# Second attention reordered within a tile, and the weight sums of setup split over two engines

### What is the reference?

```python
x = x + tanh(g_xattn[0]) * L0_xattn(layernorm(x), ctx)      # windowed attention over the features
x = x + tanh(g_ffn[0])   * L0_ffn(layernorm(x), ...)        # ternary weights
x = x + tanh(g_xattn[1]) * L1_xattn(layernorm(x), ctx, ctx) # grouped-query attention
x = x + tanh(g_ffn[1])   * L1_ffn(layernorm(x), ...)        # weights from codebooks

def bitlinear(x, w, scale):                # L0_ffn: w_gate, w_up (1376 x 512), w_down (512 x 1376)
    w_mean = mean(abs(w))                  # over the whole weight
    w_q = clip(round(w / (w_mean + EPS)), -1, 1)
    return einsum('...i,oi->...o', x, w_q * w_mean * scale)

def L1_xattn(query, key, value):           # 32 query heads, 8 key heads, head size 16
    Q, K, V = query @ Wq + bq, key @ Wk + bk, value @ Wv + bv
    w = softmax((Q @ K.T) * 16 ** -0.5)    # per batch and head, 64 x 64
    return (w @ V).reshape(B, S, 512) @ Wo + bo
```

### Which lines change?

In the second attention TensorE's body is reordered. The turning of x for tile `it+1` moves from the head of the next body into the middle of this one, q's first half goes ahead of the turned context, the scores of tile `it-1` go ahead of the K and V projections, and the row scores go ahead of the output. ScalarE takes the exponentials before the copy of K. VectorE normalizes the next x ahead of the reciprocal, multiplies y by the reciprocal right behind it, spreads K (and rounds K and q) before it spreads V, and copies the turned x between the two batches' maxima. In setup gate and up are loaded in two halves; VectorE sums the second half of each, and ScalarE the first half and the rest of 96 rows. The two sets of norm statistics become one set used twice.

```diff
 # setup: load, ScalarE, TensorE, VectorE
-            sp.dma_start(dst[:, 0:FJ - 1, :], src[0:(FJ - 1) * P, :]...).then_inc(self.loaded[w][0], 16)
-            sp.dma_start(dst[0:FR, FJ - 1, :], src[(FJ - 1) * P:FF, :]).then_inc(self.loaded[w][0], 16)
+            half = (FJ - 1) // 2
+            for n in range(2):
+                rows = slice(n * half, n * half + half)
+                sp.dma_start(dst[:, rows, :], src[n * half * P:(n + 1) * half * P, :]...).then_inc(self.loaded[w][n], 16)
+            sp.dma_start(dst[0:FR, FJ - 1, :], src[(FJ - 1) * P:FF, :]).then_inc(self.loaded[w][1], 16)
...
-            abs_sums(0)
+            abs_sums(0, (0, 2))
...
-            abs_sums(1)
+            abs_sums(1, (0, 2))
...
-                pe.wait_ge(abs_summed, sum(len(p) for p in summed[:w + 1]))
+                pe.wait_ge(abs_summed, (2, 4, 8)[w])
+                if w < 2:
+                    pe.wait_ge(vector_summed, w + 1)
...
+            def second_half_sum(w):
+                rows, at, cols = parts[w][1]
+                dve.wait_ge(rw.loaded[w][1], 32)
+                dve.tensor_reduce(sums[0:rows, w, 1:2], raw[w][0:rows, at:at + cols], AX.X, ALU.add,
+                                  apply_absolute_value=True).then_inc(vector_summed, 1)
...
+            second_half_sum(0)
             make_ternary(0)
+            second_half_sum(1)
             make_ternary(1)
...
 # second attention: TensorE
+            def turn_x(t, u):
+                pe.wait_ge(xn_ready, t + 1)
+                if not (isinstance(t, int) and t == 0):
+                    pe.wait_ge(q_copied, t)
+                for k in range(KD):
+                    mm = pe.transpose(pX[:, k, :], xn[:, u, k * P:(k + 1) * P], sh.ident[:, :])
+                mm.then_inc(x_turned, 1)
+
             def body(it, a, live, past):
                 o = 1 - a
-                if live(0):
-                    pe.wait_ge(xn_ready, it + 1)
-                    if past(0, 1):
-                        pe.wait_ge(q_copied, it)
-                    for k in range(KD):
-                        mm = pe.transpose(pX[:, k, :], xn[:, a, k * P:(k + 1) * P], sh.ident[:, :])
-                    mm.then_inc(x_turned, 1)
...
                 if live(0):
+                    pe.wait_ge(xT_copied, it + 1)
+                    if not past(0, 1):
+                        pe.wait_ge(wq_sorted, KD)
+                    project_q((0, 1))
                     pe.wait_ge(ctx_loaded[a], 16 * (it - a) + 32)
...
                     mm.then_inc(turned, 1)
-                    pe.wait_ge(xT_copied, it + 1)
-                    if not past(0, 1):
-                        pe.wait_ge(wq_sorted, KD)
-                    project_q((0, 1))
+                if live(-1):
+                    pe.wait_ge(max_copied, it)
+                    scores(it - 1, o, 0)
+                if live(0):
                     pe.wait_ge(cT_copied, it + 1)
...
                     mm.then_inc(kv_done, 1)
-                if live(-1):
-                    pe.wait_ge(max_copied, it)
-                    scores(it - 1, o, 0)
-                if live(0):
                     project_q((2, 3)).then_inc(q_done, 1)
...
                     scores(it - 1, o, 1)
+                if live(0):
+                    pe.wait_ge(k_rounded, it + 1)
+                    pe.wait_ge(q_rounded, it + 1)
+                    if past(0, 1):
+                        pe.wait_ge(max_copied, it)
+                    row_scores(it, 0, 0)
+                    row_scores(it, 0, 1)
+                if live(1):
+                    turn_x(it + 1, o)
                 if live(-2):
...
-                    project_out(it - 2, 0, 3)
-                if live(0):
-                    pe.wait_ge(k_rounded, it + 1)
-                    pe.wait_ge(q_rounded, it + 1)
-                    if past(0, 1):
-                        pe.wait_ge(max_copied, it)
-                    row_scores(it, 0, 0)
-                    row_scores(it, 0, 1)
-                if live(-2):
-                    project_out(it - 2, 3, 6)
+                    project_out(it - 2, 0, 6)
...
+            turn_x(0, 0)
             over_tiles(pe, body, 0, 2)
 # second attention: ScalarE
+                if live(-1):
+                    exp(it - 1, 0, 0)
+                    exp(it - 1, 0, 1)
+                if live(0):
                     act.wait_ge(kv_done, it + 1)
                     if past(0, 1):
                         act.wait_ge(k_spread, it)
                     act.activation(KT[:, :, :]..., pC[:, 0, :], ACT.Identity, bias=bk[:, :]).then_inc(k_copied, 1)
-                if live(-1):
-                    exp(it - 1, 0, 0)
-                    exp(it - 1, 0, 1)
-                if live(0):
                     act.wait_ge(q_done, it + 1)
 # second attention: VectorE
-                if live(0) and past(0, 1):
-                    dve.wait_ge(x_turned, it + 1)
-                    dve.tensor_copy(xT[:, :, :], pX[:, :, :]).then_inc(xT_copied, 1)
...
+                if live(1):
+                    normalize(it + 1, o)
                 if live(-2):
...
                     dve.reciprocal(rec[:, :, :, :], den[:, :, :, :]).then_inc(inverted, 1)
+                    dve.wait_ge(inverted, it - 1)
+                    if past(-2, 1):
+                        dve.wait_ge(y_low, it - 2)
+                    dve.tensor_tensor(yT..., yraw[:, :, :, :], rec[:, :, :, :], ALU.mult).then_inc(normed, 1)
                 if live(0):
                     dve.wait_ge(k_copied, it + 1)
-                    for b in range(BPT):
...
-                            v = dve.tensor_tensor(dst, src, bias, ALU.add)
-                    v.then_inc(v_spread, 1)
                     for q in range(KP):
...
                                     QT[:, a, :, :, :]...).then_inc(q_rounded, 1)
+                    for b in range(BPT):
...
+                            v = dve.tensor_tensor(dst, src, bias, ALU.add)
+                    v.then_inc(v_spread, 1)
                 if live(-2):
                     dve.wait_ge(y_high, it - 1)
...
-                if live(1):
-                    normalize(it + 1, o)
                 if live(0):
                     for b in range(BPT):
...
                             dve.tensor_reduce(nmax[:, gp, b, :], pM[gp][:, :, :], AX.X, ALU.max, negate=True).then_inc(maxed, 1)
+                        if b == 0 and live(1):
+                            dve.wait_ge(x_turned, it + 2)
+                            dve.tensor_copy(xT[:, :, :], pX[:, :, :]).then_inc(xT_copied, 1)
```

More of the change, by code:

```diff
@@ L69, in __init__ @@
         self.gate, self.up, self.down = sb("raw_gate", [P, FJ, D]), sb("raw_up", [P, FJ, D]), sb("raw_down", [P, KD, FF])
-        self.loaded = [[c.enter_context(nc.semaphore(f"w0_raw_loaded{w}_{k}")) for k in range(1 if w < 2 else KD)] for w in range(3)]
+        self.loaded = [[c.enter_context(nc.semaphore(f"w0_raw_loaded{w}_{k}")) for k in range(2 if w < 2 else KD)] for w in range(3)]
     def load(self, sp, io, w):
@@ L74, in load @@
             dst, src = (self.gate, self.up)[w], io[("L0_ffn_w_gate", "L0_ffn_w_up")[w]]
-            sp.dma_start(dst[:, 0:FJ - 1, :], src[0:(FJ - 1) * P, :].rearrange("(j p) k -> p j k", p=P)).then_inc(self.loaded[w][0], 16)
-            sp.dma_start(dst[0:FR, FJ - 1, :], src[(FJ - 1) * P:FF, :]).then_inc(self.loaded[w][0], 16)
+            half = (FJ - 1) // 2
+            for n in range(2):
+                rows = slice(n * half, n * half + half)
+                sp.dma_start(dst[:, rows, :], src[n * half * P:(n + 1) * half * P, :].rearrange("(j p) k -> p j k", p=P)).then_inc(self.loaded[w][n], 16)
+            sp.dma_start(dst[0:FR, FJ - 1, :], src[(FJ - 1) * P:FF, :]).then_inc(self.loaded[w][1], 16)
         else:
@@ L107, in prepare @@
         stat_ready, aggregated, std_ready, step = sem("stat_ready"), sem("aggregated"), sem("std_ready"), sem("vector_step")
-        abs_summed, totals, scaled, ternary = sem("abs_summed"), sem("totals"), sem("scaled"), sem("ternary")
+        abs_summed, vector_summed, totals, scaled, ternary = sem("abs_summed"), sem("vector_summed"), sem("totals"), sem("scaled"), sem("ternary")
         transposed, copied_act, copied_dve, gates = sem("transposed"), sem("copied_act"), sem("copied_dve"), sem("gates")
         block = c.enter_context(nc.Block())
-        whole = [(P, 0, (FJ - 1) * D), (FR, (FJ - 1) * D, D)]
-        summed = [whole, whole, [(P, o * FF, FF) for o in range(KD)]]
         HALF = (FJ - 1) // 2
         by_rows = [(P, 0, HALF * D), (P, HALF * D, HALF * D), (FR, (FJ - 1) * D, D)]
-        parts = [by_rows, by_rows, summed[2]]
+        parts = [by_rows, by_rows, [(P, o * FF, FF) for o in range(KD)]]
         first_part = [0, 3, 6, 10]
@@ L182, in _, with abs_sums @@
             n = 0
-            def abs_sums(w, ks=None):
+            def abs_sums(w, ks):
                 nonlocal n
-                for k, (rows, at, cols) in enumerate(summed[w]):
-                    if ks is None or k in ks:
```

(79 more changed lines are left out.)

### Where does the old version spend its time?

How to read it: one execution, slowest core, us unless ns; L and a number is a source line. 1 busy time by engine, 2 the same in 40 slices (tenths; PEclk the granted TensorE clock), 3 DMA queues, 4 the chain that set the end, 5 groups by cost and what they waited for, 6 DMA issues and landing times. The chain is left out here.

```text
span 910.5 us, 17687 instructions
## 1 busy us (share of the span) xinstructions
PE 793.5 (87%) x6401; PEld 584.7 (64%) x6416; DVE 721.3 (79%) x1418; ACT 591.4 (65%) x1149; POOL 109.1 (12%) x121
## 2 busy tenths in 40 slices
PE   0358999999999997599999868999999999859997
PEld 0246777677777666255555457777777787637876
DVE  6477688788888888689999788888788788855678
ACT  0886687878787779487888535666756756644420
POOL 5005422332233222000000010000000000000000
PEclk9959999999999998799999969999999999987999
DMA  8700000000000000410000070000000000000004
GB/s 308 274 1 24 13 16 22 12 12 23 12 12 12 12 1 2 119 24 1 0 0 0 1 143 19 12 24 13 12 23 12 12 23 1 1 1 1 1 4 181
DMA packets 20143, 31.45 MB, mean 35 GB/s; under 512 B 5184, under 2 KB 6336, under 8 KB 20096
## 3 DMA queue, kind: packets, MB, share of 16 engines
q1 hardware_dynamic: 19600, 30.76, 11.4%
q10 hardware_dynamic: 336, 0.07, 0.0%
q0 software_dynamic: 160, 0.00, 0.0%
HBM read 26.63 MB, written 4.19 MB: 34 GB/s over the span
## 5 line engine op out<-in xcount | busy, mean ns | idle before, releaser
L595 PE MATMUL a_pM<-a_KM,a_QD 128*128 128x192 f32 x512 | 113.8, 345 | 1.8 <-PEq L89 1.1
L781 DVE TENSOR_REDUCE a_nmax<-a_pM 128x8 fp32r<-128x384 f32 x128 | 69.4, 543 | 56.8 <-PE a_pM L597 56.6
L582 POOL TENSOR_TENSOR a_VM<-a_vT,ones 32x544 f32<-32x544 f32 x64 | 87.3, 1363 | 189.0 <-PE a_pY L620 125.1
L620 PEld LDWEIGHTS a_pY<-a_ET,a_VM 128*64 128x64 f32 x2176 | 73.4, 139 | 49.3 <-issue 46.0
L595 PEld LDWEIGHTS a_pM<-a_KM,a_QD 128*128 128x128 f32 x512 | 81.8, 189 | 15.6 <-issue 8.9
L671 ACT ACTIVATE a_E<-a_pM 128x384 f32<-128x384 f32 x128 | 63.0, 493 | 40.2 <-PE a_pM L604 39.3
L620 PE MATMUL a_pY<-a_ET,a_VM 128*64 128x48 f32 (+2 forms) x2176 | 86.4, 227 | 2.2 <-ACT a_yraw L696 2.2
L789 DVE STREAM_TRANSPOSE a_ET<-a_E 128x1024 f32<-128x1024 f32 x64 | 78.2, 1223 | 1.2 <-ACT a_E L671 1.2
L1218 PE MATMUL a_pX<-a_xT,a_wq 128*128 128x128 f32 x512 | 68.9, 290 | 0.9 <-DVE a_xT L1407 0.9
L1218 PEld LDWEIGHTS a_pX<-a_xT,a_wq 128*128 128x128 f32 x512 | 62.9, 200 | 5.3 <-DVE a_xT L1407 2.1
L1467 DVE TENSOR_REDUCE a_nmax<-a_pM 128x8 f32<-128x512 f32 x64 | 41.2, 686 | 28.7 <-PE a_pM L1222 28.7
(11 more groups left out here) (310 smaller groups left out, 1743.6 us busy)
## 6 DMA issues: line engine op xcount, KB each, us to landing
a_ctx<-in_ctx SPq DMA_DIRECT2D x32, 256.0 KB
x<-in_x SPq DMA_DIRECT2D x4, 1024.0 KB, 9.4
out<-x SPq DMA_DIRECT2D x16, 256.0 KB, 2.0
w_raw_down<-in_L_ffn_w_down SPq DMA_DIRECT2D x4, 688.0 KB, 14.6
w_raw_gate<-in_L_ffn_w_gate SPq DMA_DIRECT2D x1, 2560.0 KB, 18.9
w_raw_up<-in_L_ffn_w_up SPq DMA_DIRECT2D x1, 2560.0 KB, 17.5
f0w<-in_L_ffn_codes SPq DMA_DIRECT2D x4, 512.0 KB, 9.5
a_wq_in<-in_L_xattn_Wq SPq DMA_DIRECT2D x1, 1024.0 KB, 5.5
```

The lines of the kernel that those rows point to most:

```text
L582: pool.tensor_tensor(VM[rows, a, :, :, 0, n, :], vT[rows, :, :, :], ones, ALU.mult).then_inc(spread, 1)
L595: pe.matmul(p[:, i, :, :], QD[:, a, t, :, :].rearrange("p n t -> p (n t)"), KM[:, a, :, TB * t:TB * t + W0], start=(i == 0), stop=False, s ...
L620: mm = pe.matmul(pY[a][r // 2][rows, lo:hi], VM[:, a, j, r, :, :, :].rearrange("p e n d -> p (e n d)"), ET[:, r, at:at + hi - lo], start=( ...
L781: dve.tensor_reduce(nmax[:, m, :], pM[m % NBM][:, :, :, :].rearrange("p i r c -> p (i r) c"), AX.X, ALU.max, negate=True).then_inc(maxed, 1)
```

### How long did it take before?

| what | value |
|---|---|
| time, median of 3 runs | 913.61 us (912.24 to 914.53) |
| profiled execution: its time, its span | 912.26 us, 910.5 us |
| granted TensorE clock, mean of the span | 0.951 of full speed |
| busy: TensorE matmul, weight load | 793.5 us (87%), 584.7 us (64%) |
| busy: VectorE, ScalarE, GpSimd | 721.3 us (79%), 591.4 us (65%), 109.1 us (12%) |
| setup, to the first matmul of the first attention | 68.2 us |
| one tile of the second attention, from output to output | 16.55 us (605.10 to 621.65 us) |

### What was expected?

The prediction took ScalarE to set the pace in setup and TensorE in the second attention. Savings of 4.2 and 6.5 us summed to about 10.7 us, so 903 us, 8 times in 10 between 897 and 909.

### What happened to the run time?

Run time went down by 1.2%.

The changed kernel took 901.93 us (median of 4 runs, 900.13 to 907.08) against 914.07 us before: ratio 0.9878, 95% interval 0.9842 to 0.9915, so 12.1 us faster. Its profiled execution is the slowest of the four (907.08 us, span 905.4 us), so its span shows only 5.1 us of that.

A forecast was written before the change was run, and what follows sets the result against it.

The forecast's parts named there:

- both waits should vanish: Second attention, TensorE: waits for the residual add (0.39 us) and low part of y (0.17 us) disappear, 8.2 us at most.
- The forecast sum: Second attention: TensorE's waits, 4.4 + 3.8 = 8.2 us at most, counted as 6.5 us saved.
- The way to the other side: Second attention: V spread and low part of y 1.5 us late in 16 tiles, about 925 us; slower 0.06.

### Why the prediction came out where it did

The prediction gave 903 us: 4.2 us from setup, and 6.5 us from the second attention because two waits of TensorE would vanish. 901.93 us were measured, 12.1 us less than before.

- **Main cause.** Setup became 4.3 us shorter (68.19 to 63.91 us) and the second attention 6.7 us (292.93 to 286.19 us), because a tile takes 16.06 us instead of 16.58, now that two row scores are out of TensorE's output block and half of q fills TensorE's row ahead of the turned context. Either half alone made the kernel faster: the new setup alone took 907.46 us and the new order alone 909.09 us, against 913.16 us for the kernel before on the same chip.
- **Setup: right, in mechanism and size.** ScalarE's passes over gate and up were on the chain that closes setup. Halved, they took 2.34 us each instead of 4.47, VectorE's halves took 2.82 us where 3.2 had been estimated, and the total of the third weight started 4.36 us earlier (50.31 against 54.67 us); 4.2 us had been said.
- **Second attention: size right, reason wrong.** The prediction said that TensorE sets the tile and that its listed waits for the residual add and for the low part of y are what the order costs. In truth two loops of nearly equal length closed at the output. One is VectorE's row from the residual add to the low part of y (10.95 us without a pause) plus TensorE's output block, 5.01 us with two row scores in it. The other runs from the residual add through TensorE's context, K, V and q and ScalarE's copies to the same low part of y, and through the same output block. The change shortens both: the row scores leave the output block (4.56 us), and with q ahead of the context the way from the residual add to the end of ScalarE's rounding of y is 9.06 us instead of 10.23. Neither is enough: with only the row scores put back into the output the tile was 16.53 us, though the context waited for nothing. With only q put back behind the context it was 16.71 us; there the output waited for nothing, and TensorE's own row, with 0.76 us of waiting for the residual add in it, had become the longest loop. With both it is 16.06 us. Taking VectorE's statistics (0.69 us) out of the first loop in the old order left the tile at 16.58 us. What the row scores alone would gain in the old order was not run.
- **The step that failed** is "both waits should vanish", with V and the low part of y about 0.5 us ahead of TensorE. The wait for the residual add vanished; the one at the output stayed, 0.18 us in most tiles by the list and 0.32 us by the distance between starts. VectorE's row was as long as before (10.89 us), since normalizing the next x came into it (0.53 us) as copying x went out (0.68 us), and TensorE had become the faster of the two. With VectorE's statistics (0.69 us) moved out of that row the wait vanished, the tile fell to 15.70 us, and the kernel took 898.41 us.
- **The forecast sum** of 4.4 and 3.8 us of listed waits, cut to 6.5, met the 6.7 us of the stage by luck: it counted the waits as the price, and with the first of them lifted and the row scores back in the output block the tile was 16.53 us, almost where it had been.
- **The way to the other side**, that V and the low part of y come 1.5 us late in each tile, did not come about; the lateness was 0.18 us by the list.
- **What stays open.** The stages sum to 11.0 us and the medians say 12.1 (7.8 to 14.4 by the interval). The last stage, the same code everywhere, took 91.3 to 95.4 us in the traces, at a granted clock of 0.89 down to 0.86. So kernels of almost the same tile lie apart in time: 907.46 us for the new setup with the old order (mean granted clock of its runs 0.949 to 0.959), 912.77 us with the row scores put back (0.948 to 0.950). Runs of one kernel differ too: the changed kernel took 900.13 us at 0.953 and 907.08 us at 0.946. What chooses the clock, the kernel or the single run, is not settled.

The page "Perfetto Trace Analysis" of the Trainium skill advises, in "Optimization Strategy", to find the gaps on the engine to be optimized and the semaphore that each waits for, and to make that dependency start sooner. Here this names the gaps rightly (0.39 us for the residual add), but not their price: without the first gap and with the row scores still in the output block TensorE only stood 0.70 us at the next one, and the tile was 16.53 us.

### What carries over to other kernels?

Before pricing a wait on the busiest engine, follow the loop that closes through it from tile to tile: add the other engine's row between two hand-overs, and see whether that row has pauses. If it has none and the sum is the tile, a lifted wait elsewhere only moves to the next semaphore, and work taken out of that loop shortens the tile as far as the next longest loop allows. If two loops tie, both must be shortened in one change, and an experiment that shortens one shows no gain.

### What did the runs show of the hardware?

The idle time listed ahead of a matmul understates what a wait costs: 0.18 us were listed at the output in the changed kernel, but from the start of the turned x ahead of it to the start of the output it took 0.77 us, and 0.45 us once VectorE's statistics were moved and the wait was gone, which makes 0.32 us. Distances between starts are the safer reading. And a stage that no edit touches, with 430 matmul instructions in each trace, differed by 4.1 us between the traces (91.3 us at a granted clock of 0.89, 95.4 at 0.86), about as much as the setup's whole gain, and VectorE and ScalarE were as busy in it (61.70 and 61.71 us, 25.15 and 25.13 us). So the lengths of the tile and of the stage decide what the total time can't.
